# A decoder layer on one core: the order of the first loads, the place of the scan's tables, the place of the first context keys and values

## The chip, the core and the metric

The kernel runs on one core of a Trainium2 chip. The core has five engines with a queue of instructions each, that run beside one another and meet at semaphores: TensorE (PE) multiplies matrices, VectorE (DVE) and ScalarE (ACT) work on tiles element by element, GpSimd (POOL) does a few of those, and SyncE (SP) issues the loads and stores. Matmuls write to PSUM, and VectorE or ScalarE takes the result from there ("evicts" it). The metric is the time of one execution on the device in microseconds (us).

## The reference

Four batches of 1024 tokens of width 256, in float32, go through one decoder layer. It has three parts, each adding to the residual:

```
xn = rmsnorm(layernorm(x));  x_in, z = split(xn @ in_proj);  x_in = silu(x_in)
a = sigmoid(x_in @ A_proj + b);  B = x_in @ B_proj;  C = x_in @ C_proj
h_t = a_t * sigmoid(A_base) * h_(t-1) + B_t * x_t;   y_t = <h_t, C_t>      # the scan, 512 channels x 16 states
x = x + ((y + D * x_in) * silu(z)) @ out_proj
x = x + attention(queries from layernorm(x), keys and values from ctx)     # 16 heads, 154 context tokens
x = x + block(layernorm(x))    # causal attention over 1024 tokens, then top 2 of 8 experts
```

The context comes as four batches of 154 tokens. Its keys and values depend on nothing of x.

## The kernel before

A planner written in Python (`Plan`) lists the work items of the whole program in one order, with a model clock for each engine and a price for each item (`PE_US`, `OUT_US`). Every engine's program then walks the same list and emits its own share of each item, so that the list sets the order on every queue. Each engine takes its instructions strictly in that order. Several streams of items are interleaved by `weave`: of the streams whose inputs are ready by the model clock, it takes the one that is least far along for its weight.

Each batch's scan goes by four quarters of 256 tokens. A quarter is first prepared (`prepare`): normalized x, turned by TensorE (`m_turn`), the x half of the input projection (`m_in`), B and C (`m_bc`), the a-projection (`m_A`), four steps of decays on VectorE (`m_decay`), z (`m_z`). It is then scanned (`scan`) in two pairs of channel blocks: `m_U`, a scan on VectorE with weights W from GpSimd, J (VectorE), its turning by TensorE and copy to JT, `m_y`, and after both pairs the output projection `m_out`. While one quarter is scanned the next is prepared. After two quarters, the attention to the context is woven in. An attention unit is one group of four heads by 512 queries: a first pass over the keys gives each row's maximum (`first`, `max`), the negated maxima join the query rows (`neg_rows`), a second pass gives the exponentials (`second`), and these times the values are summed (`pv`).

Three things are made before the program's streams start, written out by hand at the head of the engines' programs. SyncE issues 10 loads of constants, then 9 of the scan's weights, then (`x_load`) x of the first batch as one load, 14 small columns and lines, and x of the second batch. VectorE waits for the constants, makes bfloat16 copies of the identity and the masks, waits for the weights and for three tanh on ScalarE, and makes the scan's tables: powers of sigmoid(A_base) in `ab8`, `pwJ`, `pwU`, `gC`, `gB`, and from them `tabJ` and `ucols`. TensorE turns `ucols` (line 923), and VectorE copies it to `tabU`. Only then come the items of the list, the statistics of x (`m_stats`) first.

The context's own work stands, in every batch, beside the third quarter or its like: `x_ctx` turns the context, `split` projects keys (and queries) and GpSimd cuts them into three bfloat16 parts (`part`: cast, subtract, cast, subtract), which go to DRAM (`store`) and come back as rows for all heads (`fetch`, `fetch_q`); `values` projects the values. The parts are made in one buffer per half of the channels, so that ScalarE's eviction of a second half waits for GpSimd's parts of the first.

## Time and profile before

| | |
|---|---|
| median of 3 runs | 3885.39 us (3883.27 to 3889.07) |
| the profiled execution | 3884.88 us, of which the span of the profile is 3883.6 |
| TensorE busy | 3429.3 us, 88% of the span |
| VectorE, ScalarE, GpSimd busy | 54%, 34%, 19% |
| mean granted TensorE clock | 0.918 |

Times in the rows are microseconds from the start of the span. A timeline shows instructions in the order of their start, like ones that follow each other merged into one row with a count; what stands in brackets is how long the engine was idle before the row and what ended that. A row "SPq" is SyncE issuing a DMA: its time is that of the issue, not of the transfer. PEld rows are weight loads, which run beside the matmuls. A table of windows gives the busy time of each engine in a stretch, and the mean granted clock of TensorE there, as a share of full speed.

### The profile page before, as it was taken

Reading aid. Unit: us, or ns where it says so; the run is one execution under the profiler, and the core shown is the slowest. Engines: PE = TensorE matmul, PEld = TensorE weight load, DVE = VectorE, ACT = ScalarE, POOL = GpSimd, SP = SyncE. Lnnn points to the kernel's source line nnn. Section 1 sums busy time; section 2 is a strip of 40 time slices with the busy share of each in tenths; the row PEclk is TensorE's granted clock in tenths of the full one; section 3 lists DMA queues with packets and bytes.
Section 4 is the critical chain, followed back from the end, with each engine's and each line's share of the span. In section 5 each row is a group of like instructions: output and inputs, shape, how many; then the busy total and the mean of one; then the engine's idle time right before and its main releaser. Section 6 shows DMA issues by size and latency. Waiting matters only on the chain.

```text
span 3883.6 us, 48831 instructions
## 1 busy us (share of the span) xinstructions
PE 3429.3 (88%) x19713; PEld 2424.1 (62%) x19713; DVE 2114.3 (54%) x3890; ACT 1332.9 (34%) x1854; POOL 741.4 (19%) x601
## 2 busy tenths in 40 slices
PE   4678878899997888889999789889999978789998
PEld 3555554478876555457888555446888744437887
DVE  4555455556765455555666455655566444544554
ACT  1123433443322433343332243334333243343332
POOL 0021110012222130002322203001223213002331
PEclk9778987999998899899999899999999989898999
DMA  2011111011112121001111212010111122111211
GB/s 64 0 34 43 50 29 36 13 44 49 55 43 83 43 58 33 24 24 42 55 54 53 72 35 62 25 36 29 51 55 54 56 62 66 34 28 52 63 60 44
DMA packets 126083, 175.79 MB, mean 45 GB/s; under 512 B 19908, under 2 KB 88662, under 8 KB 125846
## 3 DMA queue, kind: packets, MB, share of 16 engines
q1 hardware_dynamic: 125858, 172.67, 15.3%
q8 instruction: 156, 2.56, 0.3%
q14 instruction: 69, 0.57, 0.0%
HBM read 148.47 MB, written 24.15 MB: 44 GB/s over the span
## 4 chain that ended last, share of the span: by engine, by line
PE 67%; DVE 11%; issue 3%; ACT 2%; SPq 1%; DMA 1%; POOL 0%; DVEq 0%; ACTq 0%; POOLq 0%
PE PS L1272 18%; PE PS L1286 18%; PE PS L930 6%; DVE mx L1776 5%; PE PS L1192 5%; PE PS L1171 4%; PE PS L1139 2%; PE PS L1220 2%; PE PS L1208 1%; PE PS L1050 1%; PE PS L1012 1%; PE PS L1036 1%; PE PS L1154 1%; PE PS L1200 1%; ACT pt L1406 1%
## 5 line engine op out<-in xcount | busy, mean ns | idle before, releaser
L1286 PE MATMUL PS<-mid,w 128*128 128x512 f32 x3072 | 780.0, 390 | 0.0
L1437 ACT ACTIVATE mid_in<-PS,eb 128x512 f32<-128x512 f32 x512 | 353.2, 690 | 983.6 <-PE PS L1272 983.5
L1286 PEld LDWEIGHTS PS<-mid,w 128*128 128x128 f32 x3072 | 578.4, 188 | 121.5
L1406 ACT ACTIVATE pt<-PS 128x1024 f32<-128x1024 f32 (+4 forms) x512 | 421.2, 861 | 458.8 <-PE PS L1174 233.3
L1776 DVE TENSOR_REDUCE mx<-PS 128x4 f32<-128x616 f32 (+5 forms) x480 | 448.0, 960 | 182.9 <-PE PS L1143 134.2
L1919 DVE CAST mid<-mid_in 128x512 fp32r<-128x512 f32 x512 | 228.0, 445 | 573.4 <-ACT mid_in L1437 572.7
L1921 DVE TENSOR_TENSOR mid<-mid_in,mid 128x512 fp32r<-128x512 f32 x512 | 378.9, 740 | 17.6
L2037 POOL TENSOR_TENSOR w<-w_in,w 128x512 fp32r<-128x512 f32 x128 | 214.7, 1679 | 825.3 <-ACT w L1429 825.3
L1171 PE MATMUL PS<-qs,keys 99*128 99x512 bf16 (+4 forms) x1024 | 287.2, 368 | 94.3 <-DVE mx L1776 52.5
L1139 PE MATMUL PS<-keys,qs 96*128 96x154 bf16 (+4 forms) x1280 | 264.1, 321 | 111.6 <-issue 62.0
L1139 PEld LDWEIGHTS PS<-keys,qs 96*128 96x128 bf16 x1280 | 108.5, 107 | 253.6 <-issue 96.0
L1171 PEld LDWEIGHTS PS<-qs,keys 99*128 99x128 bf16 (+1 forms) x1024 | 96.8, 108 | 237.2 <-DVE mx L1776 91.0
L1394 ACT CAST qs<-PS 3x1024 bf16<-3x1024 f32 x128 | 123.8, 1002 | 239.9 <-PE PS L1154 239.4
L1272 PE MATMUL PS<-h2a,w1a 128*128 128x512 f32 x768 | 205.0, 406 | 0.9 <-ACT mid_in L1437 0.9
L1272 PE MATMUL PS<-h2b,w1b 128*128 128x512 f32 x768 | 199.7, 395 | 0.0
L1272 PE MATMUL PS<-h2a,w1b 128*128 128x512 f32 x768 | 198.7, 394 | 0.0
L1272 PE MATMUL PS<-h2b,w1a 128*128 128x512 f32 x768 | 197.3, 392 | 0.0
L2037 POOL TENSOR_TENSOR w1b<-w1b_in,w1b 128x512 fp32r<-128x512 f32 x64 | 109.8, 1715 | 430.8 <-ACT w1b L1429 430.8
L1977 POOL TENSOR_TENSOR sc<-sc,half 128x4 f32<-128x4 f32 x32 | 33.9, 1058 | 784.8 <-DVE sc L1858 332.2
L1192 PE MATMUL PS<-pt,va_or_context_and_gl 128*17 128x512 f32 (+3 forms) x1536 | 175.8, 526 | 0.3
L2037 POOL TENSOR_TENSOR w1a<-w1a_in,w1a 128x512 fp32r<-128x512 f32 x64 | 99.5, 1555 | 379.0 <-ACT w1a L1429 379.0
L1272 PEld LDWEIGHTS PS<-h2a,w1a 128*128 128x128 f32 x768 | 147.2, 194 | 33.9 <-issue 2.6
(243 smaller groups left out, 5142.3 us busy)
## 6 DMA issues: line engine op xcount, KB each, us to landing
w_in<-in_L_ffn_e_w SPq DMA_DIRECT2D x128, 256.0 KB, 2.8
w1a_in<-in_L_ffn_e_w SPq DMA_DIRECT2D x64, 256.0 KB, 3.0
w1b_in<-in_L_ffn_e_w SPq DMA_DIRECT2D x64, 256.0 KB, 3.1
keys<-k_store SPq DMA_DIRECT2D x48, 192.0 KB, 3.2
raw<-w_store SPq DMA_DIRECT2D x32, 256.0 KB, 3.5
oT<-w_store SPq DMA_DIRECT2D x32, 256.0 KB, 3.4
xq_store<-parts SPq DMA_DIRECT2D x16, 384.0 KB, 3.4
qs<-xq_store SPq DMA_DIRECT2D x32, 192.0 KB, 3.4
```

The lines of the kernel that those rows point to most:

```text
L930: m = nc.tensor.matmul(dst[:, c0:c1], lhs(k), rhs(k, c0, c1), start=(k == 0), stop=(k == K - 1))
L1139: m = nc.tensor.matmul(pair(use)[:, base + c0:base + c1], qs[0:ROWS, u, j, t * P:(t + 1) * P], keys(b, s, n, j, c0, c1)[0:ROWS], start=Tru ...
L1171: m = nc.tensor.matmul(pair(use)[0:ksz, base + a:base + QW], keys(b, s, n, j, k0, k0 + ksz)[0:STACKED], qs[0:STACKED, u, j, a:QW], start=T ...
L1192: m = nc.tensor.matmul(gathered(b, s, n)[32 * j:32 * j + HD + 1, a:QW], (va_x, va)[s][0:ksz, i, n % G * HG + j, :], pt[0:ksz, slot, j % 2, ...
L1272: m = nc.tensor.matmul(h, w1[e % 2][:, k, a, f * P:(f + 1) * P], h2[c][:, k, bb, :], start=(k == 0 and (a, bb) == (0, 0)), stop=(k == KD - ...
L1286: m = nc.tensor.matmul(pair(use)[:, k * BANK:(k + 1) * BANK], w2[:, f, a, k * P:(k + 1) * P], mid[:, n % (LAG + 1), bb, :], start=(f == 0 ...
L1406: nc.scalar.activation(pt[0:ksz, index % 4, :, a:QW], pair(use).rearrange("p (j k) -> p j k", j=2)[0:ksz, :, a:QW], ACT.Exp, scale=SCALE). ...
L1437: nc.scalar.activation(mid_in[:, n % (LAG + 1), BANK:], PS[:, 6 + n % 2, :], ACT.Gelu, bias=eb1[:, e, f:f + 1]).then_inc(gelu_made, 1)
L1776: nc.vector.tensor_reduce(mx[:, unit(b, s, n) % 2, t, j0:j0 + per], src, AX.X, ALU.max).then_inc(evicted["dve"], 1)
L1919: middle.step(nc.vector.tensor_copy(hi, gelu))
L1921: nc.vector.tensor_tensor(lo, gelu, hi.bitcast(F32), ALU.subtract).then_inc(mid_made, 1)
L2037: nc.gpsimd.tensor_tensor(piece_to(e, i, 1), piece_from(e, i), piece_to(e, i, 0).bitcast(F32), ALU.subtract).then_inc(lo_made, 1)
```

## The change

- Loads: x of the first batch goes first, as two halves with a semaphore each; then the identity, the norm's gain and the input projection; then what the tables need; then the other weights, constants, columns and lines. After these come, new at this place, the first context and the weights of its projections, and x of the second batch. x of later batches comes in two halves too.
- Waits: each engine waits only for the list of loads that it needs next, and no more for all constants and weights at its head.
- Tables: they become two items of the list. `tables` stands on VectorE behind the first normalized x, `tabU` (the turning on TensorE, the casts, the copy) behind the first a-projection.
- First context: `early_context` is a stream of its own, woven into the head of batch 0. It has the context's turning, its keys' split and store, and its values, which `first_cross` has no longer.

The other items keep their code, but the list is planned anew, and the order in batch 0 differs up to the end of its attention. The core of the diff:

```diff
+LANDED, ALL_LANDED = 8.0, 26.0
...
     def prepare(self, b, q):
         done = self.work("dve", 1.1, "m_xs", b, q)
         self.clock.run("dve", 1.0)
+        if (b, q) == (0, 0):
+            self.work("dve", 10.0, "tables")
...
         done = self.through("act", "m_A", b, q)
+        if (b, q) == (0, 0):
+            self.tables = self.clock.run("dve", 0.8, self.work("pe", 0.3, "tabU"))
         yield 4, done
...
+    def early_context(self):
+
+        self.add("ctx_load", 0)
+        self.add("x_weights", 0)
+        self.add("x_load", 1)
+        yield 0.0, ALL_LANDED
+        done = self.through("act", "x_ctx", 0)
+        yield 1, max(done, self.room())
+        yield from self.split(0, CROSS, 0, 0)
+        yield 0.0, lambda: max(self.tables, self.room())
+        self.store_late()
+        yield from self.values_cross(0)
...
-        if h == 0:
+        if h == 0 and b > 0:
             done = self.through("act", "x_ctx", b)
...
     def split_cross(self, b, h):
-        if h == 0:
+        if h == 0 and b > 0:
             self.add("x_weights", b)
...
         yield from self.split_cross(0, 0)
-        yield from self.values_cross(0)
         self.keys_cross(0)
...
         self.add("x_load", 0)
-        self.add("x_load", 1)
-        run((self.mamba_head(0), 1.0))
+        run((self.mamba_head(0), 1000.0), (self.early_context(), 1.0))
...
+        table_loads = [(ab_rep[:], io["cols_A_rep"]), (ab_n[:, 0:1], io["cols_A_n"]), m_loads.pop("ab8"),
+                       m_loads.pop("Ab_half"), (cmask[:], io["c_cmask"])]
+        first_loads = [(ident[:], io["c_ident"]), m_loads.pop("norm"), m_loads.pop("in")]
...
         def tensor_program():
             pe = Queue(nc.tensor)
-            pe.wait_ge(const_in, 16 * len(const_loads))
-            pe.wait_ge(const_made, 3)
-            pe.wait_ge(mamba_w, 16 * len(m_loads))
-            pe.wait_ge(table_made, 2)
-            nc.tensor.transpose(PS[:, 0, 0:P], flat(ucols[:]), ident[:]).then_inc(tabU_turned, 1)
-            pe.wait_ge(table_made, 3)
+            pe.wait_ge(first_in, 16 * len(first_loads))
+
+            def tabU_():
+                pe.wait_ge(const_in, 16 * len(const_loads))
+                pe.wait_ge(const_made, 3)
+                pe.wait_ge(table_made, 2)
+                nc.tensor.transpose(PS[:, 7, 0:P], flat(ucols[:]), ident[:]).then_inc(tabU_turned, 1)
...
             def m_bc(b, q):
                 use = uses["m_bc", b, q]
                 wait_evicted(pe, "m_in", b, q)
+                pe.wait_ge(mamba_w, 16 * len(m_loads))
...
         def scalar_program():
             act = Queue(nc.scalar)
-            act.wait_ge(mamba_w, 16 * len(m_loads))
-            act.wait_ge(const_in, 16 * len(const_loads))
+            act.wait_ge(table_in, 16 * len(table_loads))
...
-            act.wait_ge(table_made, 1)
+            act.wait_ge(first_in, 16 * len(first_loads))
...
             def m_A(b, q):
                 wait_full("m_A", b, q)
+                act.wait_ge(table_made, 1)
...
+            def tables():
+                dve.wait_ge(table_in, 16 * len(table_loads))
+                dve.wait_ge(abase_tanh, 3)
...
+            def tabU_():
+                dve.wait_ge(const_in, 16 * len(const_loads))
+                nc.vector.tensor_copy(ident_bf[:], ident[:]).then_inc(const_made, 1)
+                nc.vector.tensor_copy(masks_bf[:], masks[:]).then_inc(const_made, 1)
+                dve.wait_ge(mamba_w, 16 * len(m_loads))
+                dve.wait_ge(tabU_turned, 1)
...
             def m_stats(b, h):
                 xb = X[:, b % 2]
                 own.settle()
-                dve.wait_ge(x_in[b % 2], 16 * (b // 2 + 1))
+                dve.wait_ge(x_in[h][b % 2], 16 * (b // 2 + 1))
...
+            def load_x(b):
+                for h in range(2):
+                    half_of = slice(h * HT, (h + 1) * HT)
+                    nc.sync.dma_start(X[:, b % 2, half_of], x[b].rearrange("(t p) d -> p t d", p=P)[:, half_of]).then_inc(
+                        x_in[h][b % 2], 16)
...
+                load_x(0)
+                for dst, src in first_loads:
+                    nc.sync.dma_start(dst, src).then_inc(first_in, 16)
+                for dst, src in table_loads:
+                    nc.sync.dma_start(dst, src).then_inc(table_in, 16)
+                for dst, src in m_loads:
+                    nc.sync.dma_start(dst, src).then_inc(mamba_w, 16)
+                for dst, src in const_loads:
+                    nc.sync.dma_start(dst, src).then_inc(const_in, 16)
+                for dst, src in line_loads:
+                    nc.sync.dma_start(dst, src).then_inc(lines_in, 16)
```

The order of instructions at three places follows. A row names the line, the operation, what it writes and reads, and the size of what it writes; x4 is four alike.

The first place is VectorE's start; here the end of the tables and the start of the statistics before (`tabJ`, `tabU` are tables, `m_st` and `m_mv` statistics of x).

```order
L1497 TENSOR_TENSOR tabJ<-cmask,pwJ 128x64
L1500 MEMSET tabU 128x256
L1503 COPY tabU<-PS 64x16x8 x2
L1513 BN_STATS m_st<-X 128x6 x4
L1517 BN_AGGR m_mv<-m_st 128x2 x4
L1513 BN_STATS m_st<-X 128x6 x4
L1517 BN_AGGR m_mv<-m_st 128x2 x4
L1538 TENSOR_SCALAR m_sc<-m_mv 128x8
```

Of the change, first where the normalized x (`rows_or_th_or_z`) is made and the tables (`w_mamba` holds `ab8`) begin:

```order
L1579 TENSOR_TENSOR m_sc<-m_sc,m_mv 128x8
L1558 TENSOR_SCALAR rows_or_th_or_z<-X,m_mv,m_sc 128x256 x2
L1594 TENSOR_SCALAR X<-X,m_sc 128x256 x2
L1498 TENSOR_SCALAR w_mamba<-w_mamba 128x4
L1501 TENSOR_SCALAR w_mamba<-w_mamba 128x16
L1502 TENSOR_SCALAR w_mamba<-w_mamba 128x16
```

and where the tables end:

```order
L1518 TENSOR_TENSOR ucols<-cmask,pwU 128x64 x2
L1521 TENSOR_TENSOR tabJ<-cmask,pwJ 128x64
L1526 CAST ident_bf<-ident 128x128
L1527 CAST masks_bf<-masks 128x256
L1530 MEMSET tabU 128x256
L1533 COPY tabU<-PS 64x16x8 x2
L1626 TENSOR_SCALAR rows_or_th_or_z<-rows_or_th_or_z 128x1024
L1631 TENSOR_TENSOR zx<-rows_or_th_or_z 128x128
```

The statistics and the normalized x have moved ahead of all tables, and the first decay (`rows_or_th_or_z` from itself, then `zx`) now follows the table of U instead of the normalized x.

The second place is TensorE's start. Before (`ucols` is the U table to be turned, `m_xT` the turned x, `xin` its projection, `bcs` B and C):

```order
L923 MATMUL PS<-ident,ucols 128x128
L940 MATMUL PS<-ident,rows_or_th_or_z 128x128 x4
L930 MATMUL PS<-m_xT,w_mamba 128x256 x8
L930 MATMUL PS<-xin,w_mamba 32x256 x4
L930 MATMUL PS<-xin,w_mamba 128x256 x16
L930 MATMUL PS<-m_xT,w_mamba 128x256 x8
L978 MATMUL PS<-bcs,sel_n 128x256
```

and of the change (`va_or_context_and_gl` holds the context, `w_qkv` its weights):

```order
L966 MATMUL PS<-ident,rows_or_th_or_z 128x128 x4
L956 MATMUL PS<-m_xT,w_mamba 128x256 x8
L956 MATMUL PS<-xin,w_mamba 32x256 x4
L956 MATMUL PS<-xin,w_mamba 128x256 x16
L950 MATMUL PS<-ident,ucols 128x128
L1109 MATMUL PS<-ident,va_or_context_and_gl 128x77 x4
L956 MATMUL PS<-va_or_context_and_gl,w_qkv 128x154 x4
L1141 MATMUL PS<-w_qkv,va_or_context_and_gl 77x256 x2
L1143 MATMUL PS<-bcs,ones 77x256
L956 MATMUL PS<-m_xT,w_mamba 128x256 x8
L1141 MATMUL PS<-w_qkv,va_or_context_and_gl 77x256 x2
L1143 MATMUL PS<-bcs,ones 77x256
```

The turning of the table went behind the a-projection (128x256 x16), and with it the context's turning (128x77), the keys (128x154) and the values (77x256) came in ahead of and behind z.

The third place is TensorE in the third quarter's second pair. Before (the scan's U from `BU`, queries from `xT`, z, J, values, y from `JT`):

```order
L930 MATMUL PS<-va_or_context_and_gl,w_qkv 128x154 x2
L1012 MATMUL PS<-BU,zT 128x16x16 x4
L930 MATMUL PS<-xT,w_qkv 128x512 x4
L930 MATMUL PS<-m_xT,w_mamba 128x256 x8
L1023 MATMUL PS<-ident,J 128x128 x8
L1114 MATMUL PS<-w_qkv,va_or_context_and_gl 77x256 x2
L1116 MATMUL PS<-bcs,ones 77x256
L1114 MATMUL PS<-w_qkv,va_or_context_and_gl 77x256 x2
L1116 MATMUL PS<-bcs,ones 77x256
L1036 MATMUL PS<-CJ,JT 128x64 x2
```

and of the change (`keys,qs` is a first pass, `qs,keys` a second, `pt` the exponentials, `neg` the maxima):

```order
L1039 MATMUL PS<-BU,zT 128x16x16 x4
L1166 MATMUL PS<-keys,qs 128x154 x20
L956 MATMUL PS<-m_xT,w_mamba 128x256 x8
L1181 MATMUL PS<-ident_bf,neg 3x128 x16
L1166 MATMUL PS<-keys,qs 128x154 x8
L1198 MATMUL PS<-qs,keys 77x512 x4
L1166 MATMUL PS<-keys,qs 128x154 x4
L1198 MATMUL PS<-qs,keys 77x512 x4
L1219 MATMUL PS<-pt,va_x 17x512 x4
L1050 MATMUL PS<-ident,J 128x128 x8
L1181 MATMUL PS<-ident_bf,neg 3x128 x16
L1166 MATMUL PS<-keys,qs 128x154 x4
```

The context's keys and values have left, and between U and the turning of J now stand the first pass of unit 0 (16 matmuls) and 16 more of the next, its second pass and half of its values; before, the first such rows followed the output projection. Between the third and the fourth output projection of batch 0 stood 52 first-pass, 16 second-pass, 32 maxima matmuls and four rows of values; in the change 8, 4, none and two.

## Rows read from the trace of the kernel before

**Rows 1.** The page's first part: busy time, share of the span, instructions, by engine.

```profile
PE 3429.3 (88%) x19713; PEld 2424.1 (62%) x19713; DVE 2114.3 (54%) x3890; ACT 1332.9 (34%) x1854; POOL 741.4 (19%) x601
```

**Rows 2.** Timeline of the first 80 us: start, duration, engine, what; idle before it.

```profile
0.74 0.40 SPq L2074 DMA_DIRECT2D ident<-in_c_ident  x1
...
17.53 0.17 DVE L1464 TENSOR_SCALAR w_mamba<-w_mamba 128x4 f32<-128x4 f32 x1 [8.84 <-ACT ab_n L1310]
...
22.56 0.60 SPq L2095 DMA_DIRECT2D w_qkv<-in_L_xattn_Wv  x1
...
26.51 0.23 DVE L1497 TENSOR_TENSOR tabJ<-cmask,pwJ 128x64 f32<-128x64 f32 x1
...
28.38 1.41 DVE L1513 BATCH_NORM_STATS2 m_st<-X 128x6 f32<-128x256 f32 x4
...
30.23 1.40 DVE L1513 BATCH_NORM_STATS2 m_st<-X 128x6 f32<-128x256 f32 x4
...
37.65 1.09 PE L940 MATMUL PS<-ident,rows_or_th_or_z 128*128 128x128 f32 x4 [10.32 <-DVE rows_or_th_or_z L1528]
...
47.60 9.02 PE L930 MATMUL PS<-xin,w_mamba 128*32 128x256 f32 x40 [1.11 <-ACT xin L1330]
...
58.33 0.69 DVE L1596 TENSOR_SCALAR rows_or_th_or_z<-rows_or_th_or_z 128x1024 f32<-128x1024 f32 x1 [20.06 <-ACT rows_or_th_or_z L1343]
...
59.36 0.39 DVE L1602 TENSOR_TENSOR F<-rows_or_th_or_z 128x128 f32<-128x128 f32 x1
```

**Rows 3.** DMA issues in the first 40 us: count, size, time from issue to landing.

```profile
X<-in_x SPq DMA_DIRECT2D x2, 1024.0 KB, 7.1
...
w_mamba<-in_L_attn_in_proj_w SPq DMA_DIRECT2D x1, 1024.0 KB, 5.3
...
ident<-in_c_ident SPq DMA_DIRECT2D x1, 64.0 KB, 1.8
```

**Rows 4.** The page's DMA issues, the fetch of query rows.

```profile
qs<-xq_store SPq DMA_DIRECT2D x32, 192.0 KB, 3.4
```

**Rows 5.** Timeline of 190 to 262 us, the third quarter's scan.

```profile
216.09 0.69 PE L930 MATMUL PS<-va_or_context_and_gl,w_qkv 128*128 128x154 f32 x4
...
218.99 0.69 DVE L1602 TENSOR_TENSOR F<-rows_or_th_or_z 128x128 f32<-128x128 f32 x1
...
222.40 1.89 PE L1012 MATMUL PS<-BU,zT 128*128 128x256 f32 x8
...
231.38 0.61 POOL L2026 CAST parts<-tokens 128x512 bf16<-128x512 f32 x1 [0.84 <-ACT tokens L1378]
...
235.90 1.18 POOL L2032 TENSOR_TENSOR parts<-tokens,parts 128x512 bf16<-128x512 f32 x1
...
238.62 7.44 SPq L2136 DMA_DIRECT2D keys<-xk_store  x12
...
242.35 1.97 PE L1023 MATMUL PS<-ident,J 128*128 128x128 f32 x8 [10.84 <-DVE J L1695]
...
244.11 1.91 PE L1114 MATMUL PS<-w_qkv,va_or_context_and_gl 128*77 128x256 f32 x4
...
246.10 5.51 SPq L2150 DMA_DIRECT2D qs<-xq_store  x9
...
250.00 1.11 PE L1036 MATMUL PS<-CJ,JT 128*128 128x64 f32 x4
```

**Rows 6.** Windows: stretch, length, busy PE, PEld, DVE, ACT, POOL, then the clock.

```profile
194.60:257.10 62.50, 47.69 (x201) 36.34 (x201) 33.92 (x52) 9.81 (x18) 20.21 (x24) 0.75 0.20 53
257.10:310.10 53.00, 44.59 (x295) 30.55 (x295) 30.81 (x53) 16.76 (x17) 2.50 (x2) 0.83 0.03 8
```

**Rows 7.** The second of these stretches: matmuls reading keys, then exponentials, then maxima.

```profile
257.10:310.10 53.00, 10.67 (x68) 5.59 (x68) 0.83 0.03 8
```

```profile
257.10:310.10 53.00, 5.07 (x32) 0.55 (x32) 7.94 (x8) 0.83 0.03 8
```

```profile
257.10:310.10 53.00, 3.56 (x32) 3.02 (x32) 1.45 (x8) 0.83 0.03 8
```

More of the change, by code:

```diff
@@ L150, in __init__ @@
         self.done = {}
+        self.tables = NEVER
     def add(self, *item):
@@ L246, in mamba_head @@
     def mamba_head(self, b):
-        self.work("dve", 2.4, "m_stats", b, 0)
+        self.work("dve", 2.4, "m_stats", b, 0, after=LANDED * (b == 0))
         yield 2, self.clock.at["dve"]
@@ L372, in split_cross @@
     def split_cross(self, b, h):
-        if h == 0:
+        if h == 0 and b > 0:
             self.add("x_weights", b)
@@ L1491, in by_place @@
                     [t.shape[0], n, CL])
-            for h in range(2):
-                own.step(nc.vector.tensor_tensor(by_place(ucols[:, h, :], None), by_place(cmask[:], None),
-                                                 by_place(pwU[:], CL), ALU.mult))
-            own.settle()
-            nc.vector.tensor_tensor(by_place(tabJ[:], None), by_place(cmask[:], None),
-                                    by_place(pwJ[:], CL), ALU.mult).then_inc(table_made, 1)
-            dve.wait_ge(tabU_turned, 1)
@@ new lines, in tabU_ @@
+            def tabU_():
[4 more added lines that the diff above has]
+                dve.wait_ge(tabU_turned, 1)
+                chained(nc.vector.memset(flat(tabU[:]), 0.0))
+                for h in range(2):
+                    rows_h = slice(h * HALF, (h + 1) * HALF)
+                    m = nc.vector.tensor_copy(tabU[rows_h, :, h * CL:(h + 1) * CL],
+                                              PS[rows_h, 7, 0:P].rearrange("p (n c) -> p n c", n=N))
+                m.then_inc(table_made, 1)
+                dve.wait_ge(table_made, 3)
```

103 lines of the change are left out of this document (49 added, 54 removed).

## The prediction

> **What bounds the kernel now.** I read the page first, for the share of each engine: TensorE is busy 88% of the span [rows 1], so over most of the 3883.6 us work taken off TensorE or idle time before it is what can be won. Then I read the timeline of the first 80 us, because there TensorE is nearly empty. Its first real matmul, the turning of x, starts at 37.65 us and waits for VectorE [rows 2]. VectorE spends 17.53 to 26.74 us on some forty small chained instructions that make the scan's tables, and only then, at 28.38, the statistics of x [rows 2]. Loads stand behind this: small constants and scan weights are issued from 0.74 us on, x as the twentieth load. This start is a pure chain, serial and beside nothing, so each us taken from it moves the rest of the program forward.
>
> The third thing to see is the stretch of the third quarter of the scan, 194.6 to 257.1 us, in which the context's keys and values and the first queries are made: 62.5 us, of which TensorE is busy 47.69 at a mean granted clock of 0.75 [rows 6]. In it TensorE waits 10.84 us at 242.35 for VectorE's J, and from 244.11 to 250.00 it makes the values while the scan's next matmuls stand behind them [rows 5]. From 257.1 on TensorE is busy 44.59 of 53.0 us with the last scan and the first attention units together [rows 6].
>
> **The change part by part.** Times below are in the frame of the profiled execution: 3884.88 us, that is its span of 3883.6 and 1.3 around it; the median of the three runs, 3885.39, lies 0.5 above it, and I add that at the end.
>
> *x first.* The two halves of x are issued at 0.74 and about 1.2 us, where the first two loads stand now [rows 2]. How fast they land alone no row shows. The nearest is the 1 MB of the input projection, which with only small loads ahead landed 5.3 us after its issue [rows 3]; both halves are 1 MB, so the second is in at about 1.2 + 5.3 = 6.5 us. The first half's statistics take 1.85 us (28.38 to 30.23 [rows 2]) and can be done by then. From the start of the second half's statistics to TensorE's first matmul the chain, with its two trips to GpSimd, takes 37.65 - 30.23 = 7.42 us [rows 2], nothing of which changes. First matmul at 13.9 instead of 37.65: **23.7 us won**. Bounds: as slow as x now, 7.1 us with megabytes ahead [rows 3], gives 1.3 + 7.1 + 7.42 = 15.8, so 21.9; as quick as the identity's 64 KB, 1.8 us [rows 3], puts the first half at 2.5 and the chain of 37.65 - 28.38 = 9.27 behind it, so 11.8 and 25.8. The input projection, issued near 2.8 us, lands by 8 to 10 (5.3 to 7.1), before it is used at 15.
>
> *Tables beside the projections.* They are not removed. The 9.2 us now follow the normalized x on VectorE, from about 14.5 to 24. Projections cover them: from the first matmul to the end of the a-projection (47.60 + 9.02 = 56.62) are 19.0 us [rows 2], and VectorE waited 20.06 us there, until 58.33 [rows 2]. They have some 8 us to spare; without that cover they would cost 9.2. The turning of the U table on TensorE and its copy to SBUF, under 1.5 us in all, lie beside ScalarE's eviction, which ends 1.7 us after the a-projection: 0, with 0.5 as the upper bound. The casts of identity and masks go the same way. ScalarE's three tanh now wait only for their own loads, issued by about 6 us (ten loads at 0.4 to 0.6 each [rows 2]) and landing by 13.1 at 7.1; nothing is queued behind them but the eviction of the first matmul at 14. That is 0, and if those loads came later it would hold the chain.
>
> *Context keys and values beside the first scan.* ctx, its weights and the second x come at the end of the first list of loads. The last of the weights is issued at 22.56 now [rows 2] and lands by 29.7 at 7.1 us; TensorE gets there at 56.6 - 23.7 = 33. So TensorE loses nothing: it has idle time behind the a-projection while VectorE makes the decays. On ScalarE the eviction of z waits for the decays anyway. On GpSimd the eight part instructions stand ahead of the first W, which is not used until the scan. What this does cost is on VectorE, where the decays are the path. Now the same part work runs beside the decays of the fourth quarter, and a product that takes 0.39 us at 59.36 took 0.69 at 218.99 [rows 2, 5]: 0.30 more. I take two lengthened instructions for each of two parts, four by 0.30: **1.2 us lost**; bounds 0, and all eight part instructions in full, at the 512-column prices of 0.61 and 1.18 [rows 5] four each, 7.2.
>
> The Trainium skill speaks against this move (SBUF — State Buffer, Who interferes with whom): a VectorE instruction with two SBUF inputs and a GpSimd instruction that reads SBUF exclude each other, and the later one waits for the whole of the other. By that the sum would lose 7.2 instead of 1.2 and come to 16.5 won. The product's 0.69 agrees with the exclusion, but shows a wait for a part of an instruction.
>
> *The third quarter.* The keys' two splits (0.69 each) and the values (244.11 to 250.00, 5.9) leave it [rows 5]: 7.3 us. But the planner lets the first attention unit start one scan step earlier, and that adds a wait. The first pass needs query rows from DRAM. The second half of the queries now follows the a-projection, which ends at 216.1 [rows 5], and with its matmuls (2.3, the keys' 0.69 by width) and eviction it reaches GpSimd at about 219. There a part takes 231.38 to 237.08, 5.7 us [rows 5]. SyncE then issues the store, and the twelve loads of keys ahead of the queries, 7.44 us, although the keys have long been ready; three of nine query loads, 1.8; the landing 3.4 [rows 4, 5]. With 1.5 for store and ones this sums to 238.9. TensorE would be there at about 227, behind the U matmuls that end at 224.3 and the queries' [rows 5]. So it waits some 12 us, and queued behind are z, J and y of the scan; VectorE has two maxima of that pass ahead of its J. The wait of 10.84 before J is in that time already. Net, the wait adds about 2.5. In exchange the first two units move ahead. Of the 68 matmuls that read keys between the two output projections (10.67 us) 12 stay there, of the 4 rows of probabilities times values (5.07) two, of the rows of maxima (3.56) none [rows 7], as the order of the change has it: 8.8 + 2.5 + 3.6 = 14.9 us moved from after 257.1 to before it.
>
> So the third output projection comes about 14.9 + 2.5 - 7.3 = 10 us later against its surroundings, and the next stretch, busy with TensorE 44.59 of 53.0, is shorter by up to 14.9. I take these as equal: **0**. Bounds: nothing regained, 10 lost; the moved work fills the wait and only the keys and values leave, 7.3 won.
>
> Later batches load x in two pieces and keep their order otherwise; 0.
>
> **Sum.** 23.7 - 1.2 + 0 = 22.5 us; 3884.9 - 22.5 = 3862.4, with 0.5 for the runs' median **3863**.
>
> **Rivals.** What counts as no change here is within 0.2%, 7.8 us, about what a measurement of this kernel can tell.
>
> *The moved attention fills idle time.* For it: TensorE is idle 14.8 of the 62.5 us [rows 6]. Against: the query rows cannot be there sooner than their chain of stores and loads. It gives 22.5 + 7.3: 3856.
>
> *Table or weight loads come late.* All loads share one queue and 2 MB go ahead of the tables' inputs. For it: the loads behind the big ones took 7 us. Against: they are issued by 6, not at 10. If ScalarE is released at 18 instead of 14, the sum is 18.5: 3867.
>
> *The gain is given back.* Batch 0's attention is planned anew, its rows reach TensorE in another order for hundreds of us, and one wait such as the 10.84 before J costs that much. With two more of them, 22.5 - 21.7 = 0.8: 3885, no change. Against: the same work is there, and TensorE is kept busy by two streams.
>
> *Slower: the stop before the first attention pass holds the scan.* TensorE takes its rows in order; if it stands 12 us for queries, goes on at a lower granted clock (0.75 in that stretch now), and the scan's J waits behind 14.9 us of attention at twice the time, 29.8, with none of it regained because the last quarter is bound by the chain of scan and J, then the price is 12 + 29.8 - 7.3 = 34.5, against 22.5: 3863 + 34.5 = 3898. It decides from the point where the third output projection starts later than 257.1 + 7.8 = 265 in the changed run. Against: TensorE is busy 44.59 of 53.0 afterwards, so taking work away there must pay.
>
> *It does not do what it says:* if x were not the limit, the first matmul would stay near 37. The chain shows no other input to it.
>
> **How the numbers follow.** Forecast (3863, its own range 3855 to 3870) 0.67; moved work fills idle time 0.12; late loads 0.10; given back 0.07; slower 0.04. Faster by over 0.2%: 0.67 + 0.12 + 0.10 = 0.89; same 0.07; slower 0.04. The range reaches from the best start with keys and values off (25.8 + 7.3 = 33.1 won: 3852) to the worst start with the third quarter late (21.9 - 1.2 - 10 = 10.7 won: 3875); I set 3851 to 3876.
>
> **What would show it.** In the changed profile: the first turning matmul at 12 to 16 us; the tables at 14 to 24 with TensorE in projections; the first decay at about 34.6; a wait of TensorE ahead of its first pass over keys for query rows, near 12 us; the third output projection about 24 - 10 = 14 us earlier than 257.1 and the fourth about 22 earlier than 310.1. It is wrong if the first matmul moves and the fourth output projection does not, or if that moves and the end does not.

## The result, and the profile after

The changed kernel took 3851.07 us in the median of four runs (3844.56 to 3861.26), against 3884.99 for four of before: a ratio of 0.9912, with a 95% interval from 0.9886 to 0.9938. The forecast was 3863, so the direction was right and the gain 12 us too small. The profile below is of the run of 3861.26 us, the only one of the four within the forecast's own range of 3855 to 3870; that is part of the story.

With all that was run later there are 36 runs of the changed kernel and, beside those four, 91 of the kernel before, on several chips. Their means are 3852.2 ± 3.5 and 3885.8 ± 1.8 (twice the standard error): **33.6 ± 3.9 us won, where my sum had 22.5.**

The start is as it was forecast. Timeline of the first 50 us of the changed kernel, with the rows that answer to [rows 2]:

```profile
0.74 0.99 SPq L2109 DMA_DIRECT2D X<-in_x  x2
...
5.05 1.41 DVE L1543 BATCH_NORM_STATS2 m_st<-X 128x6 f32<-128x256 f32 x4 [2.72 <-DMA X<-in_x]
...
6.90 1.41 DVE L1543 BATCH_NORM_STATS2 m_st<-X 128x6 f32<-128x256 f32 x4
...
10.95 0.22 ACT L1334 ACTIVATE w_mamba<-w_mamba 128x16 f32<-128x16 f32 x1 [8.93 <-DMA cmask<-in_c_cmask]
...
14.32 1.08 PE L966 MATMUL PS<-ident,rows_or_th_or_z 128*128 128x128 f32 x4 [14.32 <-DVE rows_or_th_or_z L1558]
...
14.86 0.16 DVE L1498 TENSOR_SCALAR w_mamba<-w_mamba 128x4 f32<-128x4 f32 x1
...
23.89 0.22 DVE L1521 TENSOR_TENSOR tabJ<-cmask,pwJ 128x64 f32<-128x64 f32 x1
...
24.10 9.02 PE L956 MATMUL PS<-xin,w_mamba 128*32 128x256 f32 x40 [1.11 <-ACT xin L1356]
...
34.83 0.69 DVE L1626 TENSOR_SCALAR rows_or_th_or_z<-rows_or_th_or_z 128x1024 f32<-128x1024 f32 x1 [0.52 <-ACT rows_or_th_or_z L1370]
...
39.54 0.48 DVE L1648 TENSOR_TENSOR P<-kappa,F 128x128 f32<-128x128 f32 x1
...
40.33 0.48 POOL L2065 TENSOR_TENSOR parts<-tokens,parts 128x154 bf16<-128x154 f32 x1
...
41.26 2.05 POOL L2024 TENSOR_TENSOR W<-P,w_mamba 128x512 f32<-128x512 f32 x2
...
41.85 1.60 DVE L1654 COPY F<-ends 128x128 f32<-128x128 f32 x1
...
43.31 0.27 DVE L1655 COPY zx<-ends 128x128 f32<-128x128 f32 x1
...
45.31 1.22 DVE L1666 TENSOR_TENSOR zx<-zx,xin 128x1024 f32<-128x1024 f32 x1
46.62 1.02 ACT L1377 ACTIVATE rows_or_th_or_z<-PS 128x1024 f32<-128x1024 f32 x1 [4.87 <-DVE zx L1666]
```

The first turning matmul is at 14.32 instead of 37.65: 7.42 us behind the second half's statistics (6.90), the length that the forecast took over from before. The tables fill 14.86 to 24.1 while TensorE projects. The first decay is at 34.83 instead of 58.33.

In the third quarter the new wait is there. Timeline of 180 to 262 us, answering to [rows 5]: SyncE's issues, then TensorE.

```profile
203.91 0.37 SPq L2147 DMA_DIRECT2D keys<-in_c_two_ones  x1
204.32 7.45 SPq L2179 DMA_DIRECT2D keys<-xk_store  x12
211.81 5.52 SPq L2193 DMA_DIRECT2D qs<-xq_store  x9
...
215.99 3.03 PE L1166 MATMUL PS<-keys,qs 96*128 96x154 bf16 x20 [10.76 <-DMA qs<-xq_store]
222.45 5.97 PE L956 MATMUL PS<-m_xT,w_mamba 128*128 128x256 f32 x16 [3.43 <-DVE mx L1808]
...
237.96 1.97 PE L1050 MATMUL PS<-ident,J 128*128 128x128 f32 x8
...
247.93 3.73 PE L1077 MATMUL PS<-w_mamba,F 128*128 128x256 f32 x16
```

TensorE stands 10.76 us for the query rows (forecast some 12). J, for which it waited 10.84 us in [rows 5], is now ready when it comes. The third output projection starts at 247.93, 9.2 earlier than before.

So far all is as I had summed it. What I had no term for stands in the clock column of the windows. The rows cut the program at its first turning matmul, the fourth output projection, batch 0's first mixture step and the end; the number ahead of the last two is the mean granted clock, where 1 is 2.4 GHz and the lower level, 1.2 GHz, counts 0.5. First the kernel before, here with its opening, then the changed one:

```profile
0.00:37.60 37.60, 0.44 (x1) 0.18 (x1) 15.71 (x80) 1.68 (x4) 3.60 (x7) 1.00 0.56 165
37.60:310.10 272.50, 200.47 (x965) 153.81 (x965) 143.19 (x269) 49.16 (x70) 32.53 (x34) 0.80 0.05 14
310.10:799.60 489.50, 414.53 (x2820) 246.61 (x2821) 258.92 (x490) 184.11 (x237) 67.14 (x66) 0.87 0.13 35
799.60:3883.60 3084.00, 2813.88 (x15930) 2023.53 (x15928) 1696.46 (x3053) 1097.94 (x1544) 638.15 (x495) 0.94 0.17 48
```

```profile
14.30:294.40 280.10, 200.94 (x957) 154.89 (x957) 148.65 (x315) 49.53 (x71) 31.12 (x34) 0.79 0.08 22
294.40:768.60 474.20, 403.16 (x2827) 243.08 (x2828) 260.03 (x487) 182.76 (x236) 66.49 (x66) 0.89 0.13 36
768.60:3860.00 3091.40, 2824.51 (x15930) 2029.98 (x15928) 1691.22 (x3057) 1099.02 (x1544) 638.73 (x495) 0.93 0.17 48
```

The stretch of batch 0's attention (the row before the last) is 15.3 us shorter with nearly the same number of instructions. TensorE's busy time in it falls from 414.5 to 403.2, at a clock of 0.89 instead of 0.87; the other 4.0 us are idle time. The last row is 7.4 us longer, with the code of before and nearly its order: some 70 of its 15930 matmuls, all in batch 0's mixture, stand some places elsewhere, and the first 1600, which hold them, take 358.4 us against 357.7. TensorE does not do less or more there: it does the same at another clock. As whole programs these two profiles have nearly the same mean clock, 0.918 and 0.917, and their spans are 23.6 us apart, which is the sum's 22.5 within 1.1.

### The profile page after: what moved, and what is told of

It is laid out like the page before. It is cut to its first block, busy times and chain, and to the rows that moved or that the text cites. A ratio compares the mean times of both kernels' runs of the same rounds, so it can differ in the third digit from the quotient of the medians.

```text
span 3860.0 us, 48846 instructions
## 1 busy us (share of the span) xinstructions
PE 3428.6 (89%) x19713; PEld 2428.0 (63%) x19713; DVE 2106.5 (55%) x3890; ACT 1333.0 (35%) x1854; POOL 739.9 (19%) x601
## 3 DMA queue, kind: packets, MB, share of 16 engines
q8 instruction: 156, 2.56, 0.3%
## 4 chain that ended last, share of the span: by engine, by line
PE 76%; DVE 14%; ACT 4%; issue 3%; DMA 1%; SPq 1%; POOL 0%; DVEq 0%; ACTq 0%; POOLq 0%
PE PS L1299 18%; PE PS L1313 18%; PE PS L956 9%; DVE mx L1808 6%; PE PS L1219 5%; PE PS L1198 4%; PE PS L1166 3%; PE PS L1247 3%; PE PS L1235 2%; PE PS L1077 2%; PE PS L1039 2%; PE PS L1063 2%; PE PS L1181 1%; PE PS L1227 1%; PE PS L1067 1%
## 5 line engine op out<-in xcount | busy, mean ns | idle before, releaser
L1953 DVE TENSOR_TENSOR mid<-mid_in,mid 128x512 fp32r<-128x512 f32 x512 | 377.8, 738 | 17.6
```

The costliest lines, as they stand in the source:

```text
L1953: nc.vector.tensor_tensor(lo, gelu, hi.bitcast(F32), ALU.subtract).then_inc(mid_made, 1)
```

## The experiments

Two theories stood against each other. *Clock theory*: the change wins its start and nothing else by work or waits; the rest is TensorE's time at the lower clock, which differs from run to run. *Order theory*: the replanned batch 0 wins the rest. In the table, "clock" is the mean granted clock of all runs of a kernel, and the last column puts every run at a clock of 0.918 by the slope that runs of one kernel show among themselves, 3.0 us for 0.001 (correlation 0.94). Kernels "in the same rounds" were run in turn on one chip.

| kernel | runs | median us | mean us | clock | mean at 0.918 |
|---|---|---|---|---|---|
| before | 91 | 3884.5 | 3885.8 ± 1.8 | 0.9162 | 3880.6 |
| changed | 36 | 3853.1 | 3852.2 ± 3.5 | 0.9195 | 3856.7 |
| new start, old order of batch 0 | 24 | 3851.3 | 3854.0 ± 4.8 | 0.9188 | 3856.4 |
| tables ahead of x's statistics | 12 | 3868.1 | 3868.7 ± 5.3 | 0.9202 | 3875 |
| old load order, context early | 9 | 3868.0 | 3864.4 ± 5.2 | 0.9203 | 3871 |
| first pass held | 7 | 3868.4 | 3865.3 ± 6.2 | 0.9151 | 3857 |
| keys fetched early | 12 | 3854.9 | 3853.8 ± 4.9 | 0.9188 | 3856 |
| planner told of 12 us | 6 | 3851.0 | 3851.5 ± 5.1 | 0.9197 | 3857 |
| waits of batch 0 filled in part | 6 | 3844.0 | 3844.9 ± 12.2 | 0.9237 | (see there) |
| waits of batch 0 filled | 6 | 3839.5 | 3835.3 ± 11.5 | 0.9278 | (see there) |

That the clock lengthens a run, and is not only the mark of a longer wait, is seen in two profiles of one kernel, the new start alone. Its second (the last row of its windows below) has 369 us at the lower clock in the later batches, TensorE busy 2799.75 us and a length of 3070.30. Its first has 431 us:

```profile
774.40:3868.10 3093.70, 2825.11 (x15930) 2031.21 (x15928) 1694.76 (x3053) 1098.76 (x1544) 639.25 (x495) 0.93 0.17 48
```

With the same instructions TensorE is busy 25.4 us longer, and the stretch is 23.4 us longer. Nor does the mean clock rise only because the start is shorter: the windows put the opening, in which TensorE is idle, at 1.00, and 23.3 us less of that would have lowered the mean of before from 0.9162 to 0.9157.

**The changed kernel again** (no edit).

> The changed kernel once more, nothing edited. Clock theory: what the median won beyond the 23 us of the start is less time of TensorE at the lower granted clock, and that differs from run to run of one and the same program. Then the times spread over 10 us or more again, and they fall in a line with the mean granted clock of each run, 0.001 of it worth about 3.9 us (0.001 of a span of 3850 us). Order theory: the replanned batch 0 wins the rest in every run; then the times lie within some 4 us near 3848 and the first profiled run, 3861, was the odd one out.

Six runs spread over 21 us, 3842.13 to 3863.39, in a line with their clock: 0.921 for the quickest, 0.915 for the slowest (by the 3.0 us above, where 3.9 were expected). One program on one chip spreads more widely than the 12 us that I had missed. Third, fourth, fifth and sixth times, beside the kernels below:

> The changed kernel a third time, nothing edited, on the chip on which the others of this call run. At equal granted clock the ten runs so far stand 24 us under the kernel before (3855.8 against 3879.8 at 0.918, by 3.1 us for 0.001 of the clock). I expect 3856 at 0.918 again, within 3, and a median between 3848 and 3862 by what clock the runs get.

> The changed kernel a fourth time, nothing edited, to stand beside the three below on one chip. 16 runs so far have a mean granted clock of 0.9194, the kernel before 0.9165 in 50. Clock made by the order of batch 0: 0.919 to 0.920 again, median 3849 to 3855, and in the stretch from the fourth output projection to the first mixture step 90 to 110 us at the low clock, against 130 in both profiles of before. Luck alone: 0.917, 3860, and 130.

> The changed kernel a fifth time, beside the next one. If the new order of batch 0 wins 5, its median stands about 5 under that of the new start with the old order; batch 0 from the first turning matmul to the first mixture step takes 748 to 758 us, as in four profiles. If it wins nothing, the two medians agree within 3.

> The changed kernel a sixth time, nothing edited, to stand beside kept_full in the same rounds: 3850 within 8, as in 28 runs so far.

Medians 3850.22, 3842.31, 3855.25 (the fifth) and 3861.31; at 0.918 each of the six groups has a mean between 3855 and 3858.

**The kernel before again** (no edit).

> The kernel before once more, nothing edited: a second profile of it. If the granted clock is set by the order of the instructions, the stretches of the profile have the low clock where the first profile had it (47.8 us of it from the fifth to the sixth output projection, 17.1 from the thirteenth to the fourteenth). If it differs by itself from run to run, they differ by some tens of us in these stretches, and the time by half of that, as it was between the two profiles of the changed kernel (3861 and 3851). Its runs together with the others of before should give a mean granted clock of 0.917 if the changed kernel's 0.919 comes from its order, and nearer to 0.918 if both are luck.

Its attention stretch has 129.7 us at the lower clock again. The two stretches named ahead have 51.2 instead of 47.8 and 27.5 instead of 17.1, and others between two output projections differ by up to 16 us. So part of the pattern belongs to the order of instructions and part to the run.

**The new start alone.** Keys and values go back into the third quarter; behind the start every engine has the old order.

```diff
 def early_context(self):
...
     yield 0.0, ALL_LANDED
-    done = self.through("act", "x_ctx", 0)
-    yield 1, max(done, self.room())
-    yield from self.split(0, CROSS, 0, 0)
...
-    yield from self.values_cross(0)
...
     yield from self.split_cross(0, 0)
+    yield from self.values_cross(0)
     self.keys_cross(0)
```

> Loads and tables as in the changed kernel, but the context's keys and values where they were, in the third quarter; behind the start every engine's order is that of before. Both theories: first turning matmul at 14.3 us instead of 37.65, and first decay at 34.8. Clock theory: 23 us won are carried to the fourth output projection (310.1 less 23 = 287), and at the end 23 us won with the clock's spread of 5 to 10 around it, so a median of 3855 to 3868. Order theory: exactly the start's 23 are won, 3862, and the changed kernel is faster than this one by 11 in the same rounds.

> The new start with the old order of batch 0 behind it, a second time. Clock made by the order of batch 0: the stretch from the fourth output projection to the first mixture step is 490 us again with 130 us at the low clock (491.3 and 133 in its first profile; 471 to 480 and 90 to 110 in the changed kernel), the mean clock 0.917, the median 3857 to 3863, some 8 slower than the changed kernel. Luck alone: no difference from the changed kernel that holds in both calls.

> The new start with the old order of batch 0, a third time. Batch 0 from the first turning matmul to the first mixture step takes 760 us again, with 229 to 239 at the low clock; the median is about 5 above that of the changed kernel if the order of batch 0 wins anything, and within 3 of it if not.

Medians 3859.01, 3847.54 and 3852.26: some 5 above the changed kernel in the same rounds the first two times, 3 below it the third (3855.25). Over all runs the difference is 1.8 ± 5.9. **The start alone has the whole gain that can be measured, 31.8 ± 5.1; that the early context adds anything is not shown.** Within batch 0 the two orders do differ. Windows of the start alone (its second profile), same cuts:

```profile
14.00:283.10 269.10, 197.30 (x965) 150.92 (x966) 151.72 (x317) 49.15 (x70) 32.51 (x34) 0.82 0.09 23
283.10:773.90 490.80, 412.95 (x2819) 245.59 (x2820) 258.69 (x490) 184.01 (x237) 66.98 (x66) 0.87 0.13 35
773.90:3844.20 3070.30, 2799.75 (x15930) 2015.65 (x15928) 1694.27 (x3053) 1098.58 (x1544) 638.44 (x495) 0.94 0.17 48
```

The middle stretch is 488 to 492 us in all five profiles of the old order (mean 490.3, of which 129.0 at the lower clock) and 471 to 480 in all six of the changed kernel (475.7, of which 101.8): 14.6 us shorter, of which 9.4 are TensorE's busy time and 5.2 its idle time. The stretch ahead of it is 269.5 against 276.5, 7.0 us longer. Together the new order wins 7.6 us in batch 0. But the later batches, whose code is the same and whose order nearly so, took 3080.7 in the mean of the five and 3085.5 in that of the six, and this alone ranges from 3070 to 3094 within one kernel: the 7.6 drowns in it.

**The old load order with the context early**, and **the new load order with the tables at VectorE's head.** In the first the small loads go ahead of x; both put the tables before x's statistics:

```diff
 def mamba_head(self, b):
+    if b == 0:
+        self.work("dve", 10.0, "tables")
+        self.tables = self.clock.run("dve", 0.8, self.work("pe", 0.3, "tabU"))
     self.work("dve", 2.4, "m_stats", b, 0, after=LANDED * (b == 0))
```

> The context's keys and values beside the first scan and batch 0 planned anew as in the changed kernel, but small loads first, x last and the tables ahead of x, as before. Both: first turning matmul at 37 to 38. My forecast's terms: -1.2 for contention and 0 in the third quarter, so 3884 to 3888, not different from before. Order theory: the 11 us by which the changed kernel beats the start's 23 are won here, 3873. Clock theory: the fourth output projection is some 8 us later than 310.1 (the changed kernel lost 23.3 - 15.6 there), and the end is 3880 to 3893 by what clock is granted.

> The changed kernel with its new order of loads, but the scan's tables stand on VectorE ahead of x's statistics, as before. It tells how the 23 us of the start divide. The tanh runs at 11 us, the tables then take 9.2 and the U table 1.5 or more for its loads, so x's statistics begin at about 22 and the first turning matmul comes 9.3 later, at 31 to 33: about 17 of the 23 us are the tables' place and 6 the order of loads. At equal clock (0.918) the end is then 3856 + 17 = 3873. If the place of the tables did not matter, first matmul at 14 and 3856.

The first of them missed its aim: its first turning matmul is at 29.06, not 37 to 38, since its tables wait for five loads only, so it holds 8.6 us of the start. At 0.918 it stands 9 under before: that start, and nothing from the context that can be told from it. The second divides the start. Its timeline:

```profile
10.85 0.22 ACT L1333 ACTIVATE w_mamba<-w_mamba 128x16 f32<-128x16 f32 x1 [8.83 <-DMA cmask<-in_c_cmask]
...
22.75 1.41 DVE L1542 BATCH_NORM_STATS2 m_st<-X 128x6 f32<-128x256 f32 x4
...
31.93 1.12 PE L965 MATMUL PS<-ident,rows_or_th_or_z 128*128 128x128 f32 x4 [10.30 <-DVE rows_or_th_or_z L1557]
```

x lies ready, and its statistics wait for the tables until 22.75. The place of the tables is 31.93 - 14.32 = 17.6 of the 23.3 us, the order of loads 5.7. At the end it is 17.9 above the changed kernel in the same rounds (3868.12, 3850.22): what is lost at the head arrives whole.

As run, without the step to 0.918, these two won 21.5 ± 5.5 and 17.1 ± 5.6 us on the kernel before, some 12 more than the 8.6 and 5.7 of their starts, at clocks of 0.9203 and 0.9202. So the rise of the clock does not hang on how early the first matmul comes.

**The wait for query rows.** Three edits: the keys fetched right behind the values (the call moves from `first_cross` to the end of `early_context`), so that the 7.45 us of issues no longer stand before the query fetches; the planner told that the first rows come 12 us later; the first pass held until the third output projection.

```diff
-        yield from self.split_cross(0, 0)
-        self.keys_cross(0)
...
+        self.keys_cross(0)
```

```diff
-            self.fetched[b, u] = max(self.clock.at["pe"], stored) + FETCHED
+            self.fetched[b, u] = max(self.clock.at["pe"], stored) + FETCHED + 12.0 * ((b, u) == (0, 0))
```

```diff
-            yield 0.0, lambda: self.fetched.get((b, u), NEVER)
+            yield 0.0, lambda: self.fetched.get((b, u), NEVER) if ("m_out", 0, 2) in self.uses else NEVER
```

> The changed kernel with one edit: the twelve fetches of context keys (and the ones) are issued right behind the values, not between the store of the queries and their fetch. Only SyncE's order changes. If TensorE's wait of 10.76 us for query rows at 216 is made by the 7.4 us that SyncE takes to issue these fetches, the wait falls to about 3 us, and the third output projection comes about 7 us earlier than 247.9. If the queries' own parts, store and landing make it, the wait stays near 10. Clock theory: of 7 us at the third output projection between 0 and 7 are left at the end, and no one pair of runs shows it; order theory: 7 faster than the changed kernel in the same rounds.

> The changed kernel with the context keys fetched right behind the values, a second time. In its first profile TensorE's wait for query rows was still there if the third projection's 245.4 is read; it was 3858.9 in the median of 6 runs, against 3853.4. If that was luck, it comes to 3850 to 3855 now; if SyncE's place of the fetches costs something, 3859 again.

> The changed kernel, but the planner is told that the first query rows come 12 us later. Only some thirty rows of TensorE's order change: J of the third quarter's second pair, and the scan's matmuls behind it, go ahead of the first pass over keys; the later attention keeps its order. If the wait of 10.8 us for query rows (predicted 12) holds the scan, the third output projection comes some 10 us earlier than 243 to 248 and the fourth also, and 5 to 10 are won in all: 3843 to 3849. If the work behind the wait is only pushed on, as when the pass was held altogether, the attention of the fourth quarter gives it back, and it stays at 3850 to 3855.

> The changed kernel, but the first attention pass is placed behind the third output projection, as in the kernel before; keys and values stay early. My forecast put the earlier pass at 0, between 10 lost and 7.3 won. Third output projection at about 229 instead of 243 to 248, since TensorE does not stop for query rows and makes no attention there. At equal clock (0.918): 3856 if it is 0; about 3863 if the earlier pass filled idle time; about 3846 if it only held the scan.

With the keys early the wait for rows falls to 3.4, as expected, but the time goes into others, and the third output projection is at 245.4, 2.5 us earlier than in the changed kernel and not 7. Waits of TensorE from 150 to 255 us in that kernel (in total, times, longest):

```profile
PE PS L1050 <- DVE J L1725: 10.0, 1, 10.0
PE PS L1166 <- DVE mx L1808: 5.6, 1, 5.6
...
PE PS L1166 <- DMA qs<-xq_store: 3.4, 1, 3.4
```

J is waited for again, 10.0 us. With the planner told, the wait is one of 11.38 for J; the third output projection comes at 238.2, as expected, but the fourth at 292.1, where the six profiles of the changed kernel have 290.7 in the mean. VectorE's chain to J is the limit of that quarter, whichever wait TensorE meets first; neither edit moves the end (3854.9 over 12 runs, 3851.0). My sentence that the old wait before J "is in that time already" held.

Held altogether, the pass costs 18 us in the same rounds (3868.37 against 3850.22), and 13.1 ± 7.1 in the mean over all runs. Windows of that kernel, from the third to the fourth output projection and from there to the mixture:

```profile
...
225.40:302.20 76.80, 58.44 (x287) 39.37 (x287) 29.96 (x54) 16.46 (x17) 3.01 (x2) 0.59 0.02 6
302.20:778.30 476.10, 407.67 (x2827) 237.61 (x2828) 255.98 (x483) 182.69 (x236) 64.96 (x65) 0.89 0.13 36
```

The third output projection comes at 225.40, but the next stretch takes 76.8 us (46.5 in the changed kernel) at a clock of 0.59, 63 us of it at the lower level. At an equal clock the kernel is at 3857, where the changed one is. So the earlier pass is worth something, and it is the clock that pays.

**Filling the waits.** The decisive run changes nothing but what TensorE does while it waits. Ahead of its three waits of 10 us and two of 5 us in batch 0 (J of four pairs, and the first pass over keys) it turns the identity into the PSUM room that the next result will overwrite.

```diff
+            def warm(use, n):
+                wait_free(pe, use)
+                for _ in range(n):
+                    nc.tensor.transpose(pair(use)[:, 0:P], ident[:], ident[:])
...
+                    warm(use, {(0, 1): 80, (1, 1): 80, (3, 0): 38, (3, 1): 38}.get((q, p), 0))
                 pe.wait_ge(j_made, group(b, q, p) + 1)
...
+                    warm(use, 80)
```

> The changed kernel with 86 turns of the identity added on TensorE, which compute nothing: 22 ahead of each of its three waits of 10 us in batch 0 (J of the first and of the second quarter, the first query rows) and 10 ahead of the two waits of 5 us for J in the fourth quarter. They fit into the waits (22 at 0.21 to 0.42 us are 5 to 9 us). If idle TensorE brings the low clock, the time at it from the first turning matmul to the fourth output projection falls from 95 to 115 us to some 50, and that stretch is 15 to 25 us shorter than 271 to 280. If the low clock comes by luck or from other work, it stays at about 100 and the stretch the same or longer.

> As kept_busy, with 80 added turns ahead of each wait of 10 us and 38 ahead of each of 5 us: at 0.116 us each, as measured, 9.3 and 4.4 us, so that under 1 us of each wait is left. If idle TensorE brings the low clock, the time at it from the first turning matmul to the fourth output projection falls from 94 to about 50, that stretch takes 255 to 262 us instead of 270 to 280, and the median is 10 to 20 under the changed kernel's. If the low clock has another cause, the low time stays at 90 or more and the time is that of the changed kernel or above.

The first, with 22 turns, filled too little: they took 2.56 us (5 to 9 expected) of a wait of 10.02 and left 7.64, and the time at the lower clock before the fourth output projection was 94 us, beside 95 to 115 in the six profiles of the changed kernel. Its six runs have a median of 3844.00 all the same, 11 below the changed kernel in the same rounds (3855.25); in the mean they lie 7.3 ± 12.7 below all runs of that kernel, so a gain is not shown. With 80 the timeline and windows are:

```profile
82.32 8.90 PE L1046 MATMUL PS<-ident 128*128 128x128 f32 x80
92.56 1.09 PE L1057 MATMUL PS<-ident,J 128*128 128x128 f32 x8 [1.34 <-DVE J L1734]
```

```profile
13.90:276.70 262.80, 216.76 (x1273) 174.66 (x1273) 148.81 (x315) 49.48 (x71) 31.11 (x34) 0.91 0.09 24
276.70:747.10 470.40, 398.51 (x2829) 241.05 (x2829) 260.05 (x487) 182.74 (x236) 66.50 (x66) 0.91 0.14 37
747.10:3817.80 3070.70, 2799.78 (x15930) 2017.10 (x15928) 1690.92 (x3057) 1098.98 (x1544) 638.50 (x495) 0.94 0.17 48
```

The turning of J takes 1.09 us behind the filled wait; behind the bare one it took 1.97 [rows 5]. The clock of the first stretch is 0.91 instead of 0.79 to 0.82. Its time at the lower level falls from 107.5 (mean of six profiles) to 47.8 us, and the stretch from 276.5 to 262.8. The profiled run, 3819.13, is the second quickest of its six; that its last row, to which nothing was added, is 14.8 us under the changed kernel's mean is within what one kernel shows there (3070 to 3094) and no effect of the turns. The median is 3839.55, with a ratio to before of 0.9865 (0.9833 to 0.9896), 22 us below the changed kernel in the same rounds and 14 below its median over all, in the mean 16.9 ± 12.0: faster than both kernels. That waits of TensorE bring the lower clock is thereby shown for batch 0 up to its fourth output projection. It also limits the last column of the table: at 0.918 this kernel would stand at 3865. 59.7 us less at the lower clock shortened that stretch by only 13.7, so a step of the clock there is worth less than 3.0 us; that much of that time lay where TensorE waits anyway is the likely reason.

## Why the prediction was off, point by point

- **x first.** 23.7 forecast, 23.3 measured (14.32 for 13.9). Right.
- **Tables beside the projections.** 0 forecast; they end at 24.1 and the decays that need VectorE start at 34.83. ScalarE's tanh, at 10.95, held nobody. Right, and the rival of late loads with it wrong.
- **Early keys and values on VectorE.** 1.2 lost forecast. From the first decay to the end of zx the chain took 58.33 to 68.20 before (its last row is 66.98 with 1.22), 9.87 us, and now 34.83 to 46.53, 11.70: 1.8 lost. The rows of before that answer to those at 39.54, 41.26, 41.85 and 45.31:

```profile
62.50 0.29 DVE L1618 TENSOR_TENSOR P<-kappa,F 128x128 f32<-128x128 f32 x1
...
62.94 2.05 POOL L1992 TENSOR_TENSOR W<-P,w_mamba 128x512 f32<-128x512 f32 x2 [26.56 <-DVE P L1618]
...
64.62 0.50 DVE L1624 COPY F<-ends 128x128 f32<-128x128 f32 x1
...
66.98 1.22 DVE L1636 TENSOR_TENSOR zx<-zx,xin 128x1024 f32<-128x1024 f32 x1
```

Some 0.7 us lie in five products like P, 0.48 instead of 0.29, which is what I had priced. The other 1.1 are one copy, 1.60 instead of 0.50, and were not in the sum: "On GpSimd the eight part instructions stand ahead of the first W, which is not used until the scan" overlooked that a W that comes late meets VectorE's chain. W started 0.15 us behind the end of P before and starts 1.24 behind it now, after GpSimd's last part. The Trainium skill's rule (SBUF — State Buffer, Who interferes with whom), by which the later of two engines waits for the whole instruction, fits the one long row, though with two instructions waited for: the copy at 41.85 begins inside the first of the two W and ends 0.14 behind the second, its like at 43.31 takes 0.27. But the eight part instructions of this case did not cost 7.2.

- **The third quarter.** The wait came as forecast (10.76 for 12). The third output projection is 13 us earlier in the mean of six profiles (forecast 14), the fourth 19 (22), both against the profile of [rows 5]; the second profile of before has them at 252.0 and 306.1. I took lost and regained as equal, 0; in the profiles of batch 0 the new order wins 7.6. Against the new start alone, where these projections start at 229.0 and 283.1 in the mean, the third is 15 us later (forecast 10) and the fourth still 8; what is regained, 14.6, comes only in the attention behind it, with 27.2 us less at the lower clock. The direction of the rival "moved attention fills idle time" was right there, but not its cause: TensorE still waits for J or for query rows.
- **The sum.** This step failed: "3884.9 - 22.5 = 3862.4, with 0.5 for the runs' median". It took the one profiled execution's clock as fixed, and had no term for it. At an equal clock the change is worth 3880.6 - 3856.7 = 23.9, give or take 1.4, which is the sum's 22.5 within that. But the mean clock rose from 0.9162 to 0.9195, and by the slope of the table that is the other 9.7 of the 33.6 measured. My range, too, had no width for a clock that spreads one program over 20 us and more, and 0.2% was not "about what a measurement of this kernel can tell": four runs against four leave 10 us to either side.
- **Given back, or slower.** Neither: the third output projection starts at 238 to 248 in all six profiles, well before 265.

Open is where the rise of the clock comes from when only the start is new. That kernel has 0.9188 over 24 runs, and the profiles of its batch 0 are like those of before (228 us at the lower clock from the first turning matmul to the mixture, 234 before). Its three profiles differ among themselves by 61 us of lower clock in the later batches. A term of some 8 us is thus measured at the end and not placed. What every kernel here shares, and before lacks, is the new loads and waits, among them x of the later batches in two pieces, which the forecast put at 0; no run takes these back, so that they raise the clock is neither shown nor excluded.

## What to carry to other kernels

A serial start can be summed from rows and arrives whole at the end, so look first for work that stands on the first chain without being needed there; of the 23 us, 18 were tables that had no need to be first. Before a sum of waits and durations becomes a time, look at the granted clock of each stretch, take several runs of the kernel before, and give the range the width that these show. A wait of TensorE costs its length and then the lower clock behind it (J's turning took 1.97 us behind a bare wait, 1.09 behind a filled one); where the wait can't be removed, matmuls that compute nothing lowered the median by 14 to 22 us here.

## What the runs showed of the hardware

- Runs of one program on one core, on one chip, spread from 3837.8 to 3883.3 us (the twelve runs of the new start's second time), with mean granted clocks of 0.925 to 0.910, with the same instructions in the same order.
- Each order of batch 0 has its own share of lower clock: 123 to 133 us of the attention stretch in five profiles of the old order, 90 to 110 in six of the new.
- The stretch of attention shortened by 14.6 us with 27.2 less at the lower clock, 0.54 to one. The Trainium skill (TensorE: Matmul & The Clock Gate, Terms) puts the penalty at half of the throttled time; this stretch agrees, though 5.2 of its 14.6 us are TensorE's idle time. Elsewhere it was less: 23.4 us for 61.4 in the later batches of the new start (0.38 to one), and 13.7 for 59.7 where the waits were filled (0.23).
- A turn of the identity, 128 columns in float32, took 0.116 us in a row of 22 (2.56 us) and 0.111 in one of 80 (8.90 us).
- A VectorE copy that met two GpSimd instructions in a row took 1.60 us and ended 0.14 behind the second; the median of 16 such copies of that kernel is 0.28.
